# Two attentions with written-out loops, and the row of maxima issued ahead of a head's loads

### What is the reference?

```python
Qh, Kh, Vh = ...                                   # first: H=8, 16 wide; second: H=16, 32 wide
scores = jnp.einsum('bqhd,bkhd->bhqk', Qh, Kh) * scale
attn = jax.nn.softmax(scores, axis=-1)             # 4096 queries, 3202 keys
ctx = jnp.einsum('bhqk,bkhd->bqhd', attn, Vh)
```

### Which lines change?

Every loop of both attentions becomes a Python loop, so each item is written out for each engine, with constant addresses and thresholds. In the SyncE queue the row of the next item is moved ahead of the loads of the next head's keys and values.

```diff
-                    with eng.Fori(0, QB // 2 - 2) as i:
+                    for i in range(QB // 2 - 2):
                         yield Item(p, kk, i * 2 + 1, 1, i)
                         yield Item(p, kk, i * 2 + 2, 0, i + 1)
...
-            yield from pair(0, True, False)
-            with eng.Fori(1, PAIRS - 1) as p:
-                yield from pair(p, False, False)
-            yield from pair(PAIRS - 1, False, True)
+            for p in range(PAIRS):
+                yield from pair(p, p == 0, p == PAIRS - 1)
...
-                if it.starts_head and not it.first and not it.final_head:
-
-                    load_kv(it.h + 1, 1 - it.k)
                 if not it.last:
                     move_row(it.n + 1, 1 - it.j, it.next_use)
+                if it.starts_head and not it.first and not it.final_head:
+
+                    load_kv(it.h + 1, 1 - it.k)
```

More of the change, by code:

```diff
@@ L348, in _ @@
                         store(it.h, it.qb - 1, 1 - it.j, it.n - 1)
+                if not it.last:
+                    move_row(it.n + 1, 1 - it.j, it.next_use)
                 if it.starts_head and not it.first and not it.final_head:
                     load_kv(it.h + 1, 1 - it.k)
-                if not it.last:
-                    move_row(it.n + 1, 1 - it.j, it.next_use)
                 if it.last:
```

### Where does the old version spend its time?

How to read it: one execution, slowest core, us unless ns; L and a number is a source line. 1 busy time by engine, 2 the same in 40 slices (tenths; PEclk the granted TensorE clock), 3 DMA queues, 4 the chain that set the end, 5 groups by cost and what they waited for, 6 DMA issues and landing times. The chain is left out here.

```text
span 5597.3 us, 103454 instructions
## 1 busy us (share of the span) xinstructions
PE 5326.1 (95%) x28684; PEld 3349.3 (60%) x28684; DVE 4013.6 (72%) x6947; ACT 3170.5 (57%) x5792; POOL 2330.6 (42%) x1156
## 2 busy tenths in 40 slices
PE   8989999999799799999999999999999996999999
PEld 6744444444377456555565556555565563777777
DVE  6688888899577688887887878888788885332331
ACT  4257777788533366666666666666666664322222
POOL 0000000000000388888888878878888886000000
PEclk9989999999899799999999999999999998999999
DMA  7521111111343311111111111111111112322220
GB/s 214 128 47 38 36 36 39 36 38 32 98 134 108 102 41 28 40 40 41 39 29 41 40 41 34 36 39 40 41 29 40 41 28 63 111 93 68 86 88 23
DMA packets 329713, 325.64 MB, mean 58 GB/s; under 512 B 185744, under 2 KB 193808, under 8 KB 327184
## 3 DMA queue, kind: packets, MB, share of 16 engines
q1 hardware_dynamic: 329232, 319.92, 21.7%
HBM read 219.18 MB, written 100.53 MB: 57 GB/s over the span
## 5 line engine op out<-in xcount | busy, mean ns | idle before, releaser
L428 DVE TENSOR_REDUCE a_maxes<-a_mscore 128x1 f32<-128x458 f32 (+4 forms) x5376 | 3040.1, 625 | 652.6 <-PE a_mscore L487 625.2
L411 ACT ACTIVATE a_prob<-a_score 128x512 f32<-128x512 f32 x4992 | 2633.7, 599 | 1252.0 <-PE a_score L496 1222.8
L496 PE MATMUL a_score<-a_q,a_k 97*128 97x512 f32 (+1 forms) x4992 | 1987.3, 432 | 60.1 <-DMA a_q<-row 37.4
L487 PE MATMUL a_mscore<-a_k,a_qm 96*128 96x458 f32 (+4 forms) x5376 | 1896.7, 416 | 53.7 <-DMA a_k<-k 52.5
L515 PE MATMUL a_acc<-a_prob,a_v 128*32 128x512 f32 x9984 | 1604.0, 605 | 0.0
L487 PEld LDWEIGHTS a_mscore<-a_k,a_qm 96*128 96x128 f32 (+1 forms) x5376 | 1478.9, 310 | 174.9 <-issue 54.1
L377 POOL TENSOR_TENSOR a_added<-a_added,a_prob 128x1024 f32<-128x1024 f32 x640 | 1530.2, 2391 | 55.8 <-POOL a_added L377 0.6
L496 PEld LDWEIGHTS a_score<-a_q,a_k 97*128 97x128 f32 (+1 forms) x4992 | 921.3, 194 | 1026.7 <-ACT a_prob L411 532.7
L374 POOL TENSOR_TENSOR a_added<-a_prob 128x1024 f32<-128x1024 f32 x128 | 305.2, 2384 | 1924.6 <-ACT a_prob L411 1914.2
L510 PE MATMUL a_acc<-a_prob,a_ones 128*1 128x512 f32 x2048 | 965.2, 594 | 0.0
L515 PEld LDWEIGHTS a_acc<-a_prob,a_v 128*32 128x32 f32 x9984 | 292.6, 109 | 298.8 <-issue 152.3
(11 more groups left out here) (205 smaller groups left out, 3867.6 us busy)
## 6 DMA issues: line engine op xcount, KB each, us to landing
a_qm<-q SPq DMA_DIRECT2D x384, 64.0 KB, 1.9
a_q<-q SPq DMA_DIRECT2D x384, 64.0 KB, 1.9
acc<-a_acc_sb SPq DMA_DIRECT2D x384, 64.0 KB
e_part<-acc SPq DMA_DIRECT2D x90, 256.0 KB, 3.5
a_k<-k SPq DMA_DIRECT2D x48, 416.0 KB, 5.8
q<-m_qout SPq DMA_DIRECT2D x128, 128.0 KB, 2.3
e_wo<-wo_split SPq DMA_DIRECT2D x32, 512.0 KB, 4.2
k<-kv_k1out SPq DMA_DIRECT2D x24, 512.0 KB, 2.9
```

Source lines behind the costliest of these rows:

```text
L411: act.activation(prob[:, t], score[SCORES[it.j][t]][:], ACT.Exp, scale=SCALE).then_inc(exp_done, 1)
L428: dve.tensor_reduce(maxes[j][:, t, c:c + 1], mscore[u % UNIT_BANKS][:, 0:wide], AX.X, ALU.max).then_inc(unit_read, 1)
L487: pe.matmul(mscore[u % UNIT_BANKS][:, 0:wide], qm[j][r:r + ROW, t:NB:NB // P], kt[kk][r:r + ROW, at:at + wide], start=True, stop=True).the ...
L496: pe.matmul(score[SCORES[it.j][t]][:], kt[it.k][r:r + C, i * P:(i + 1) * P], qt[it.j][r:r + C, :], start=True, stop=True).then_inc(score_d ...
```

### How long did it take before?

| what | value |
|---|---|
| time, median of 3 runs | 5593.9 us (5593.8 to 5606.19) |
| the profiled execution, its time and its span | 5599.11 us, 5597.3 us |
| PE, DVE, ACT, POOL busy | 95%, 72%, 57%, 42% |
| attention 0, 350 to 1430 us: PE busy | 1052.32 of 1080 us |
| attention 1, 1850 to 4680 us: PE busy | 2772.53 of 2830 us |
| score matmul L496, attention 1, median | 400 ns |
| instruction fetch, q8 and q14 | 3.56 MB and 2.16 MB, 0.3% and 0.1% of the DMA engines |
| instructions in the span | 103454 |

### Faster or slower?

Faster: a run takes 1.2% less time than it did.

| | before | after |
|---|---|---|
| median of the runs taken together (4 each) | 5600.05 us | 5535.44 us |
| range | 5593.8 to 5609.17 us | 5532.75 to 5538.16 us |
| span of the profiled execution | 5597.3 us | 5533.1 us |
| instructions | 103454 | 79585 |

The ratio is 0.9881, with a 95% interval of 0.9864 to 0.9898. The kernel became 64.6 us faster.

What follows compares the result with a forecast made beforehand. The matmul engine bounds both attentions, idle only at heads' starts. Gains of 38 us in attention 1 and 28 us in attention 0, 66 us at most less a few for small rests, gave 5532 us, within 5516 to 5560 us.

Steps and rivals of the forecast that it cites:

- The limit: Both attentions: the matmul engine is the limit, idle only where a head begins; undisturbed items take 21.66 us in attention 1.
- The row behind the loads: Heads' starts, both attentions: the row of maxima is issued behind the next head's loads; with jump waits 21.9 and 30.1 us.
- The jumps: Outer loop, both attentions: each backward jump makes the matmul engine wait, shown as "issue"; straight code has no jump.
- The clock: Behind a 2.24 us issue wait: a score matmul took 0.73 us against 400 ns, part of the surplus over idle time.
- The size for attention 1: Items 0 to 120 took 2637.17 us against 2599.2 us undisturbed: 38.0 us lost for 30.1 us of idle time.
- The size for attention 0: Its 21.9 us of waits, scaled by attention 1's ratio of 1.26, lose about 28 us.
- Register work brings nothing.: Both attentions: register work goes, but this gains nothing, as items in loops take the same 21.66 us.
- Starvation by straight code: Instruction supply: a 2.3 us stall in each of 192 items adds 440 us, about 5970 us; chance 0.08 for slower.
- The sum: Both attentions: 38 + 28 = 66 us at most, a few left for small rests; phases outside and attention starts stay.

### Why was the prediction right, and where it missed?

The main cause is that two kinds of idle gap of the matmul engine at heads' starts went away, and with them the slow clock behind the longer ones. The work is cut into items (one head, one block of 512 queries); an item's row of maxima goes to DRAM and back before its first score matmul. The waits for that row and at the outer loop's backward jumps were 52.0 us in the profiled execution (1.6 us of it at the start of attention 1, which stayed), and the two attentions together became 70.2 us shorter; 64.2 us of that reached the end. With only the row of maxima issued first the kernel took 5559.41 us, with only the loops written out 5559.9 us, each against 5602.49 us before. By the medians each alone gives about 43 us and both together about 65 us, so the two parts overlap; in the profiled executions the attentions gave 46.8, 50.1 and 70.2 us.

- **The limit.** The prediction said that inside the attentions the matmul engine sets the pace, and that items in loops run as fast as written-out ones. Right: away from the heads' starts an item takes 21.66 us in attention 1 and 17.4 us in attention 0, before and after, and with the gaps gone the matmul engine was busy for 1067.7 of 1080 us in attention 0 and 2786.9 of 2790 us in attention 1.
- **The row behind the loads.** It said the row of maxima was late because the queue issued it behind the next head's keys and values. Right: with the loops kept and only the order changed, the matmul engine's row waits fell from 18.8 to 1.2 us in attention 1, and the one left is at the attention's start. The row's way to DRAM and to the issue of its load back took 5.1 to 7.3 us behind the loads and, with the whole change, 1.4 to 3.1 us ahead of them, over fourteen heads. The loads bore the later issue: with the whole change no new wait for keys, values or queries appeared; with the order alone one of 0.7 us for queries did.
- **The jumps.** It laid the issue waits to the outer loop's backward jumps. Right: with the row first and the loops kept, five waits of 10.6 us in attention 1 stayed and cost 16.8 us. Writing the outer loop out for the matmul engine alone removed them (5539.1 us). Keeping the inner loops, of two items a turn, cost nothing (5535.36 us). The Trainium skill, "Runtime: NRT & Kernel Launch", Instruction fetch mechanics, says that instruction prefetch is sequential and that a taken branch to outside the buffered window waits for a fetch. By that rule the outer jump, back over a body of twelve written items, would stall sooner than the inner one over two. The measured costs, 21.7 us for six outer jumps and none for 24 inner ones, agree; that the wait is for a fetch is not shown by any run here.
- **The clock.** It said that the gaps cost more than their length, in part by the clock. Right for the longer ones: behind an idle stretch of 2.24 us the clock was granted at 0.50 for about 6.5 us, and that jump, with the wait of 0.87 us for the row behind it, cost 6.2 us over two items. It did not hold for every gap: in attention 1 the single row waits, of up to 1.9 us, cost little more than their own length, and so did one jump with 2.54 us idle, where the clock stayed at 1.00.
- **The size for attention 1** was 38.0 us from the intervals between items, and 37.65 us was measured. The 30.1 us of idle time set beside it contain 1.6 us at the attention's start, which lie ahead of the first marker, so the ratio of cost to idle time was 1.33 and not 1.26.
- **The size for attention 0** was the mis-sized term: 28 us, scaled from its idle time by the ratio seen in attention 1, where the markers show 32.6 us. The ratio there was 1.49. Its waits were longer, 3.1 us on average where attention 1's were 1.5 us, and the clock fell behind six of seven, against four of the nineteen past attention 1's start. The intervals in that attention itself would have shown it, as they did for the other.
- **"Register work brings nothing."** This step failed. The prediction judged it by the pace of undisturbed items. That is true of the matmul engine but not of the DMA queue. With the loops written out for the queue alone, the kernel took 5591.35 us against 5601.14 us (ratio 0.9975, 0.9961 to 0.9989), and the row waits fell from 18.8 to 10.2 us in attention 1 and from 18.6 to 13.9 us in attention 0. In attention 1 the queue then sent the keys 4.32 us ahead of the row's store, not 3.74 us, and the row's way shortened from 6.34 to 5.91 us (medians of fourteen heads); that the lead was the reason is argued, not isolated. With all loops written out and the old order, attention 1 took only 4.0 us more than with the whole change. The total was not hurt, since the reorder removes the same waits: the gain was there twice and could be had once.
- **Starvation by straight code,** the rival that would have given about 5970 us, did not come: no issue wait of the matmul engine was left inside the attentions. The bytes that the two instruction queues moved fell, from 5.7 to 5.1 MB.
- **The sum.** It was 66 us "at most", of which the forecast kept some 62 us, counted from 5593.9 us. The attentions gave 70.2 us, above that bound. That the kernel as a whole gained 64.6 us, so near the forecast, is luck in part: in the profiled executions the start, the stretch between the attentions and the ending together took 6 us longer, where the prediction had them stay. The ending alone took anything from 881.0 to 888.5 us over seven kernels in which it is the same, so the 6 us need not be an effect of the change; no cause is shown.

Open: by which way the queue's loops made the row late, and what in the other engines' loops made it later still in attention 1.

### What carries over to other kernels?

When one DMA queue carries both bulk loads and a small transfer that the next matmul waits for, issue the small one first if the bulk has slack; here it cut the small one's way from 5.1 to 7.3 us down to 1.4 to 3.1 us. A backward jump is worth removing where its body is long and the engine that jumps is the limit: here six outer jumps, over twelve written items, cost 21.7 us and 24 inner ones, over two, nothing, so writing out the outer loop alone brought all of it. Lengths between these two were not tried. Price such gaps from the intervals between markers that stand once in each item, for each stage by itself, since idle time leaves out the slow clock behind it: 21.9 us of idle time cost 32.6 us in attention 0, and some 28.5 us cost 37.65 us in attention 1.

### What did the runs show of the hardware?

The lower clock also came without a long gap. At the end of attention 0 the matmul engine (PE) was busy for 9.5 of the 10 us before the clock fell. There the last two items took 18.67 and 21.96 us with the row first and the loops kept, against 16.35 and 13.69 us in the kernel after, with no wait longer than 0.5 us in either. Here are ten microseconds from about the same place in both, 16 us behind the end of item 61, first with the row first and loops kept, then the kernel after (stretch, its length, busy time of PE, PEld, DVE, ACT, POOL, then the granted clock, DMA share and GB/s):

```profile
1425.00:1435.00 10.00, 9.74 (x33) 2.37 (x30) 0.00 (x0) 5.82 (x11) 0.00 (x0) 0.50 0.06 15
```

```profile
1417.00:1427.00 10.00, 9.34 (x53) 2.80 (x49) 0.00 (x0) 8.94 (x19) 0.00 (x0) 1.00 0.06 14
```

That is 10.6 us more for the two items. It appeared in three of the seven kernels' profiled executions (the row first and the loops kept, the outer loop written out for PE alone, all loops written out for the queue alone), and not in that of the kernel before, nor in those of the others. The marked stretch of attention 0 ends ahead of it. Runs of one kernel differ by such amounts: the kernel with PE alone written out ranged from 5531.65 to 5550.66 us, and its longest run had the lowest mean clock (0.974, against 0.978 in the shortest).
